# Linear attention with a gated recurrence: normalising output units two behind, another order for the last attention tile and steps 4 and 5, low state parts on GpSimd

## What was changed

Output units 6, 7 and 8 get other PSUM banks, and TensorE waits there for the residual additions of units 2 and 3 instead of for the last gate tanhs. On every engine the calls behind the seven full periods are put in another order: ScalarE runs the tanhs of later units ahead of the normalisations of earlier ones, VectorE normalises two units behind, the products and additions of attention tile 7 come ahead of those of gate step 5 and 6, and the low state parts of steps 9 and 10 go from VectorE to GpSimd.

```diff
--- before.py
+++ after.py
@@ -153,7 +153,8 @@
         small = ps_ctx[:, 1, 2 * DZ:3 * DZ]
 
         g_bank = [ps_x1[:, 0:H * D], ps_q[:, 0:H * D]]
-        unit_bank = [ps_k[:], ps_q[:], ps_ctx[:, 0, :], ps_ctx[:, 1, :], ps_x1[:], ps_k[:], ps_f[:], ps_i[:], ps_c[:]]
+        unit_bank = [ps_k[:], ps_q[:], ps_ctx[:, 0, :], ps_ctx[:, 1, :], ps_x1[:], ps_k[:], ps_ctx[:, 0, :],
+                     ps_ctx[:, 1, :], ps_f[:]]
 
 
         kq_in, vo_in, gate_in, out_in = sem("kq_in"), sem("vo_in"), sem("gate_in"), sem("out_in")
@@ -321,9 +322,15 @@
             reciprocal_root(6)
             reciprocal_root(7)
             state_low(5)
+            state_low(7)
             state_low(6)
-            state_low(7)
-            for u in range(len(UNITS)):
+            state_low(9)
+            second_root(0)
+            second_shift(0)
+            second_root(1)
+            second_shift(1)
+            state_low(10)
+            for u in range(2, len(UNITS)):
                 second_root(u)
                 second_shift(u)
 
@@ -464,11 +471,11 @@
                 if u == 5:
                     pe.wait_ge(w_ok, 1)
                 if u == 6:
+                    pe.wait_ge(w_ok, 3)
+                if u == 7:
+                    pe.wait_ge(w_ok, 4)
+                if u == 8:
                     pe.wait_ge(f_ok, len(STEPS))
-                if u == 7:
-                    pe.wait_ge(i_ok, len(STEPS))
-                if u == 8:
-                    pe.wait_ge(c_ok, len(STEPS))
                 pe.wait_ge(x1c_ok, T if u >= 3 else UNITS[u][0] + UNITS[u][1])
                 for j, (t, c) in enumerate(blocks(u)):
                     nc.tensor.matmul(ps[:, j * D:(j + 1) * D], x1_cols[:, t, c], wout[:, 0],
@@ -583,44 +590,45 @@
                     x1_turned(b)
 
 
+            keys_x(7)
             gates_x(5)
-            keys_x(7)
-            gate_s(0, 5)
             key_values(7)
-            gate_s(1, 5)
-            gate_s(2, 5)
+            gates_s(5)
             context(7)
             gates_x(6)
             gates_s(6)
             x1_turned(6)
-
             out_x(0)
             gates_x(7)
             gates_s(7)
             x1_turned(7)
             out_x(1)
-
             gates_x(8)
             gates_s(8)
             gates_x(9)
             gates_s(9)
+            out_s(0)
             out_g(0)
-            out_s(0)
+            gates_x(10)
             add_g(1)
-            gates_x(10)
+            gates_s(10)
             out_x(2)
-            gates_s(10)
             add_g(2)
             gates_x(11)
             out_x(3)
             gates_s(11)
             add_g(3)
             out_x(4)
+            out_x(5)
             out_s(4)
             out_g(1)
-            for u in range(5, len(UNITS)):
-                out_x(u)
-                add_g(u)
+            out_x(6)
+            add_g(5)
+            add_g(6)
+            out_x(7)
+            add_g(7)
+            out_x(8)
+            add_g(8)
 
         @block.scalar
         def _(act):
@@ -722,41 +730,42 @@
                     x1_high(b)
 
             state_high(4)
+            xk_copy(7)
             x1_whole(5)
-            xk_copy(7)
             gates_tanh(5)
             gates_tanh(6)
             x1_high(6)
-
             state_high(5)
             x1_whole(6)
             gates_tanh(7)
+            x1_high(7)
+            state_high(7)
             state_high(6)
-            x1_high(7)
-
-            state_high(7)
+            gates_tanh(8)
             x1_whole(7)
-            gates_tanh(8)
             gates_tanh(9)
+            out_tanh(0)
             g_high(0)
-            out_tanh(0)
             state_high(9)
             out_tanh(1)
             gates_tanh(10)
+            out_tanh(2)
+            state_high(10)
             normalise(0)
-            state_high(10)
-            out_tanh(2)
-            normalise(1)
             gates_tanh(11)
             out_tanh(3)
-            normalise(2)
+            normalise(1)
             out_tanh(4)
             g_high(1)
+            normalise(2)
+            out_tanh(5)
+            out_tanh(6)
             normalise(3)
+            out_tanh(7)
+            normalise(4)
+            out_tanh(8)
             for u in range(5, len(UNITS)):
-                out_tanh(u)
-                normalise(u - 1)
-            normalise(len(UNITS) - 1)
+                normalise(u)
 
         @block.vector
         def _(dve):
@@ -868,12 +877,6 @@
                 kept_state(k)
                 new_state(k)
                 next_state(k)
-
-            def state_low(k):
-                dve.wait_ge(shi_ok[k], 1)
-                t, part = STEPS[k][0], columns(k)
-                nc.vector.tensor_tensor(s_lo[:, t % 2, part], state(t)[:, part], s_hi[:, t % 2, part].bitcast(F32),
-                                        ALU.subtract).then_inc(slo_ok[k], 1)
 
             def attention_end(b):
 
@@ -937,22 +940,27 @@
                     new_state(t)
                     reciprocal_z(a)
                     next_state(t)
-                if b >= 1:
+                if b >= 1 and a < FULL_PERIODS - 1:
                     x1_low(b)
 
 
-            attention_end(6)
+            residual(6, range(H, C), y_small_ok)
+            x1_low(5)
+            residual(6, range(H), y_ok)
+            dve.wait_ge(y_ok, 7)
+            dve.wait_ge(y_small_ok, 7)
+            statistics(6)
+            variance(6)
             key_values(7)
+            kept_state(5)
             normalise(6)
-            kept_state(5)
+            reciprocal_z(7)
+            attention_end(7)
             new_state(5)
-            reciprocal_z(7)
             next_state(5)
-            attention_end(7)
+            x1_low(6)
+            normalise(7)
             step(6)
-            x1_low(6)
-
-            normalise(7)
             step(7)
             x1_low(7)
 
@@ -992,20 +1000,18 @@
 
             step(8)
             step(9)
+            second_residual(0)
             g_low(0)
-            second_residual(0)
             second_statistics(0)
             second_variance(0)
-            state_low(9)
             second_residual(1)
             second_statistics(1)
             second_variance(1)
             step(10)
-            second_normalise(0)
-            state_low(10)
             second_residual(2)
             second_statistics(2)
             second_variance(2)
+            second_normalise(0)
             second_normalise(1)
             step(11)
             second_residual(3)
@@ -1016,12 +1022,16 @@
             g_low(1)
             second_statistics(4)
             second_variance(4)
+            second_residual(5)
+            second_statistics(5)
+            second_variance(5)
             second_normalise(3)
-            for u in range(5, len(UNITS)):
+            for u in range(6, len(UNITS)):
                 second_residual(u)
                 second_statistics(u)
                 second_variance(u)
-                second_normalise(u - 1)
+                second_normalise(u - 2)
+            second_normalise(len(UNITS) - 2)
             second_normalise(len(UNITS) - 1)
 
 # ---- launch: one core; the host only packs and transposes
```

More of the change, by code:

```diff
@@ L733, in _ @@
             gates_tanh(7)
-            state_high(6)
             x1_high(7)
             state_high(7)
+            state_high(6)
+            gates_tanh(8)
             x1_whole(7)
-            gates_tanh(8)
             gates_tanh(9)
+            out_tanh(0)
             g_high(0)
-            out_tanh(0)
             state_high(9)
@@ L939, in _ @@
                     next_state(t)
-                if b >= 1:
+                if b >= 1 and a < FULL_PERIODS - 1:
                     x1_low(b)
-            attention_end(6)
+            residual(6, range(H, C), y_small_ok)
[5 more added lines that the diff above has]
+            variance(6)
             key_values(7)
+            kept_state(5)
             normalise(6)
-            kept_state(5)
+            reciprocal_z(7)
+            attention_end(7)
             new_state(5)
-            reciprocal_z(7)
             next_state(5)
-            attention_end(7)
-            step(6)
             x1_low(6)
             normalise(7)
+            step(6)
             step(7)
```

## What the kernel has to compute

```python
# x: (8, 512, 128) float32
Q = elu(x @ Wq.T + bq) + 1
K = elu(x @ Wk.T + bk) + 1
V = x @ Wv.T + bv
KV = einsum('bnd,bne->bde', K, V)
Z = einsum('bnd,bd->bn', Q, K.sum(axis=1) + 1e-6)
x = layernorm(x + (einsum('bnd,bde->bne', Q, KV) / Z[..., None]) @ Wo.T + bo)

c = in_c                                   # state, (512, 128)
for t in range(8):                         # the first axis of x is time here
    f = sigmoid(x[t] @ wf.T + c @ uf.T + bf)
    i = sigmoid(x[t] @ wi.T + c @ ui.T + bi)
    g = tanh(x[t] @ wc.T + c @ uc.T + bc)
    c = f * c + i * g
h = tanh(x @ wo.T + c @ uo.T + bo)         # the last state is added to all t
out = layernorm(x + h)
```

## The kernel as it stood

| what | value |
|---|---|
| time, median of 3 runs | 109.23 us |
| the profiled execution's own time | 109.29 us |
| its span | 107.5 us |
| mean granted TensorE clock | 0.964 |
| PE busy | 91.6 us (85%) |
| DVE busy | 83.3 us (77%) |
| ACT busy | 65.2 us (61%) |
| POOL busy | 41.8 us (39%) |
| stretch 90 to 95 us: PE, DVE, ACT, POOL busy | 4.44, 4.42, 3.48, 2.38 us |
| stretch 95 to 100 us: PE, DVE, ACT, POOL busy | 1.62, 3.88, 3.45, 2.59 us |
| stretch 100 to 107.5 us: PE, DVE, ACT, POOL busy | 0.00, 3.03, 2.70, 2.71 us |

### Profiler output for the unedited kernel

The page is one execution under the profiler, slowest core; times in us unless marked ns, Lnnn a source line. Parts: engine busy times, 40 slices in busy tenths (PEclk is TensorE's granted clock), DMA queues, the critical chain, the costliest instruction groups (busy, mean ns, idle before and its releaser), DMA issues.

```text
span 107.5 us, 1913 instructions
## 1 busy us (share of the span) xinstructions
PE 91.6 (85%) x611; PEld 78.8 (73%) x611; DVE 83.3 (77%) x236; ACT 65.2 (61%) x134; POOL 41.8 (39%) x61
## 2 busy tenths in 40 slices
PE   6989998799999999999999799988998997990000
PEld 5858987388689788888988689977998996880000
DVE  3353679989999986895899969976359989969560
ACT  2375780494876766575596623756565797685721
POOL 2014768136174092075048230424001715445740
PEclk9999999999999999999999999999999999999555
DMA  2879993000000000000000000000000032232232
GB/s 47 276 243 406 383 386 149 0 6 3 0 0 0 0 0 6 3 0 0 0 0 0 6 0 0 3 0 6 0 0 0 0 101 98 94 107 98 98 114 82
DMA packets 5269, 7.30 MB, mean 68 GB/s; under 512 B 491, under 2 KB 3084, under 8 KB 5260
## 3 DMA queue, kind: packets, MB, share of 16 engines
q1 hardware_dynamic: 4828, 6.85, 17.9%
q10 hardware_dynamic: 432, 0.33, 1.1%
HBM read 5.08 MB, written 2.10 MB: 67 GB/s over the span
## 4 chain that ended last, share of the span: by engine, by line
PE 58%; DVE 23%; ACT 9%; issue 4%; POOL 3%; POOLq 0%; DVEq 0%; ACTq 0%
PE ps_ctx L366 7%; PE ps_k L347 6%; PE ps_ctx L386 5%; PE ps_q L357 5%; ACT x L674 4%; PE ps_f L336 3%; DVE stats L974 3%; DVE x L817 3%; DVE x L966 3%; POOL rstd L280 3%; DVE s L864 2%; PE ps_x L397 2%; PE ps_ctx L376 2%; PE ps_f L420 2%; DVE new L857 2%
## 5 line engine op out<-in xcount | busy, mean ns | idle before, releaser
L293 POOL TENSOR_TENSOR s_lo<-s,s_hi 128x512 fp32r<-128x512 f32 (+1 forms) x8 | 8.1, 1010 | 23.2 <-ACT s_hi L660 23.2
L280 POOL TENSOR_TENSOR rstd<-var_eps,minus_half 128x4 f32<-128x4 f32 (+1 forms) x9 | 9.5, 1054 | 16.2 <-DVE var_eps L982 16.2
L674 ACT ACTIVATE x<-x,shift,rstd 128x128 f32<-128x128 f32 x23 | 9.8, 485 | 5.8 <-POOL shift L287 5.8
L275 POOL TENSOR_TENSOR rstd<-var_eps,minus_half 128x4 f32<-128x4 f32 x8 | 8.7, 1084 | 11.6 <-DVE var_eps L811 11.3
L817 DVE TENSOR_SCALAR x<-x,stats,rstd 128x128 f32<-128x128 f32 x32 | 11.7, 426 | 0.0
L650 ACT ACTIVATE th_f<-ps_f,half_b 128x256 f32<-128x256 f32 (+1 forms) x11 | 5.9, 532 | 7.3 <-PE ps_f L443 7.1
L266 POOL TENSOR_TENSOR k_pair<-k_rows 128x256 f32<-128x256 f32 x8 | 6.3, 788 | 8.9 <-DVE k_rows L839 8.9
L366 PE MATMUL ps_ctx<-k_rows,x_rows 128*128 128x128 f32 x64 | 8.7, 279 | 0.8 <-DVE x L828 0.5
L366 PEld LDWEIGHTS ps_ctx<-k_rows,x_rows 128*128 128x128 f32 x64 | 8.0, 191 | 1.9 <-issue 1.6
L683 ACT ACTIVATE x_hi<-ps_x 128x512 fp32r<-128x512 f32 x8 | 4.8, 598 | 7.3 <-PE ps_x L397 7.3
L828 DVE SCALAR_TENSOR_TENSOR x<-ps_ctx,z_inv,x_rows 128x128 f32<-128x128 f32 x32 | 9.0, 343 | 0.1
(11 more groups left out here) (181 smaller groups left out, 278.6 us busy)
## 6 DMA issues: line engine op xcount, KB each, us to landing
x_cols<-xt SPq DMA_DIRECT2D x8, 256.0 KB, 7.1
x_rows<-x SPq DMA_DIRECT2D x8, 256.0 KB, 7.2
out<-x SPq DMA_DIRECT2D x7, 256.0 KB, 2.2
wgate<-w_gate SPq DMA_DIRECT2D x1, 384.0 KB, 6.8
out<-x SPq DMA_DIRECT2D x2, 128.0 KB, 1.7
wkq<-w_kq ACTq DMA_DIRECT2D x1, 131.0 KB, 3.4
wvo_in<-w_vo_in ACTq DMA_DIRECT2D x1, 128.0 KB, 3.3
wout<-w_out SPq DMA_DIRECT2D x1, 128.0 KB, 6.8
```

The lines of the kernel that those rows point to most:

```text
L275: nc.gpsimd.tensor_tensor(rstd[:, b], var_eps[:, b], minus_half[:], ALU.pow).then_inc(rstd_ok, 1)
L280: nc.gpsimd.tensor_tensor(part_of(rstd, u, T), part_of(var_eps, u, T), minus_half[:, 0:nt * H].rearrange("p (t c) -> p t c", c=H), ALU.pow ...
L674: nc.scalar.activation(x1[:, t, c], x1[:, t, c], ACT.Identity, bias=shift[:, t, c:c + 1], scale=rstd[:, T + t, c:c + 1]).then_inc(y2_act_o ...
```

## On the chip

Faster: a run takes 2.4% less time than it did.

The changed kernel takes 106.95 us, the median of four runs (106.8 to 107.14), where the kernel before took 109.29 us (109.09 to 109.52, four runs). The medians differ by 2.3 us. The ratio of the runs, which isn't the quotient of these two medians, is 0.9755 with a 95% interval of 0.9719 to 0.979, which is a gain of 2.7 us (2.3 to 3.1). 107.2 us had been forecast.

The account below looks back on a forecast made before the run. The prediction took the tail to be bound by a loop over three engines, and VectorE's load after the change. Gains of 1.4 + 0.2 + 0.4 = 2.0 us gave 107.2 us, with 8 chances in 10 for 106.0 to 108.4.

Parts of the forecast that it names:

- What bound the end: The nine microseconds after TensorE's last matmul: bound by a loop over three engines, 4.81 us for two units.
- Units 6 and 7: Output units in the tail: with tanhs ahead of normalisations they cost 3.4 us instead of 4.81, saving 1.4 us.
- Units 4 and 5: Output units ahead of unit 6: the forecast named only unit 5, saving some 0.2 us more.
- Steps 10 and 11: TensorE's waits of 0.29 and 0.65 us, filled by gate products and unit 5's input product: 0.4 us gained.
- The product of unit 4 pushed back: On TensorE, unit 5's input product is longer than its gap and delays unit 4's state product; no size given.
- The attention tile: The reordered attention tile: about nothing gained, since TensorE is nearly full there.
- The way to a slower kernel: Step 10's low state part behind unit 1's root on GpSimd, 1 us later; attention tile another: 109.9 us, slower 0.04.
- The sum, 2.0 us: Whole kernel: 1.4 for units 6 and 7, 0.2 for unit 5, 0.4 for steps 10 and 11, hence 107.2 us.

Follow-up runs that it names:

- the first four experiments: Kernel before with new order of ScalarE's tail, VectorE's tail, or both; changed kernel with old attention order: ratios 0.974, 0.9987, 0.976, 0.9725.

## Looking back

### Why the prediction was right, and what in it was mis-sized

The prediction was 107.2 us and the kernel takes 106.95 us; the main cause was the one named, and the terms were not all of the right size.

- **What bound the end.** The prediction said that the last nine microseconds were a loop over three engines: residual addition and statistics on VectorE, root on GpSimd, normalisation on ScalarE, and behind that the tanh that the residual addition two units later waits for. That is the main cause, and it is shown. With nothing but ScalarE's tanhs moved ahead of its normalisations the kernel before took 107.1 us, a ratio of 0.974 (0.9685 to 0.9794), as much as the whole change with 0.9755. With a multiplication in place of the root the kernel before gained 2.1 us, as much as the three roots on its chain had become shorter (0.8, 0.8 and 0.5 us); the changed kernel gained about 0.4. A tanh with its input ready did wait behind a normalisation without its shift: the tanh of unit 5 started at 94.80 us behind a normalisation that had idled 0.97 us, and its product had been finished at 93.90. The Trainium skill says on the page "PSUM — Partial Sum Buffer", section "Engine vs sequencer instructions", that the queues of ScalarE, VectorE and GpSimd are strictly first in, first out. The trace agrees with that rule.
- **Units 6 and 7, forecast 1.4 us.** The time from the residual addition of unit 6 to that of unit 8 fell from 4.81 to 3.23 us, 1.6 us. The forecast of VectorE's load, 2.0 us for a full and 1.4 for a half unit, was 1.91 and 1.32 in the trace.
- **Units 4 and 5, forecast 0.2 us.** This is the term that was mis-sized. The prediction counted one round of the loop, from unit 6 to unit 8, and for unit 5 only its distance to unit 6, which fell from 2.17 to 1.92 us as forecast. But the loop had gone round once before: the chain that ended last ran from the residual addition of unit 4 over its root and its normalisation to the tanh of unit 6. From unit 4 to unit 6 it took 5.24 us and takes 4.15, which is 1.1 us where the sum had 0.2. The missing 0.8 us lie between units 4 and 5 (3.07 us before, 2.23 after), where the tanh of unit 5 stood behind a normalisation that waited 0.97 us for its shift.
- **Steps 10 and 11, forecast 0.4 us gained from filled gaps on TensorE.** From the state of step 9 to the last state it took 9.76 us (80.27 to 90.03) and takes 9.14 (80.54 to 89.68), 0.6 us less. The gap of 0.29 us on TensorE was filled, and a wait of 0.27 us for the low state part on GpSimd came in its place. That the filled gap was what helped isn't shown, and the traces speak against it: in step 10 the forget gate's tanh now ended at 83.50 us, but VectorE took it up only at 84.82 (84.89 before). What helped step 11, by the traces, is that one normalisation of output units instead of two stands ahead of its gate tanhs on ScalarE: the forget gate's tanh started at 88.22 us where its product had been done at 87.57, and now starts at 87.85, with the product done at 87.81. That is the same cause as in the tail; it wasn't tried alone.
- **The product of unit 4 pushed back, as the prediction had said.** The last state came 0.35 us earlier, 0.95 us if the two traces are laid on each other at the last unchanged transposes (0.33 of that was there at the state of step 9 already). More than half of it was lost again, since the input product of unit 5 stands ahead of the state product of unit 4: the residual addition of unit 4 started at 92.55 us instead of 92.33, which is 0.38 us earlier once the traces are laid on each other.
- **The attention tile, forecast about nothing.** With its old order put back the changed kernel took 106.83 us, ratio 0.9725 (0.9662 to 0.9788), no slower than with the new one. TensorE's wait where this part begins grew from 0.78 us, for the gate products, to 1.44 us, for the products of keys and inputs that stand first now, and later waits shrank.
- **The way to a slower kernel**, the low state part behind a root on GpSimd, cost 0.27 us on TensorE, not one microsecond: that root had ended at 86.10 and the state part, which started at 86.63, had waited for its high part from ScalarE and not for GpSimd.
- **VectorE's normalisation two units behind**, which gives the change its name, is worth nothing that could be measured: with it alone the kernel took 109.55 us, ratio 0.9987 (0.9951 to 1.0023). The prediction put the gain on ScalarE's tanhs, which was right.
- **The sum, 2.0 us.** With the traces laid on each other the gain is 0.4 us up to unit 4, 1.1 from there to unit 6 and 1.6 on to unit 8, 3.1 us in all. That the measured time, 2.3 us less by the medians, lies so near the forecast is in part luck: the profiled execution of the changed kernel came to the unchanged transposes 0.6 us later than that of the kernel before, which is no part of the change.

Between the start of the unchanged transposes of attention tile 5 and the start of the last normalisation the traces show this, one execution each:

| kernel | us | less than before |
|---|---|---|
| before | 45.64 | |
| before, VectorE's tail alone new | 45.53 | 0.11 |
| before, ScalarE's tail alone new | 43.08 | 2.56 |
| before, both tails new | 42.93 | 2.71 |
| changed, attention order put back | 42.86 | 2.78 |
| changed | 42.58 | 3.06 |
| before, cheap root | 43.52 | 2.12 |
| changed, cheap root | 42.01 | 3.63 |

These single executions hint that all of the change outside the two tails is worth about 0.35 us, 0.28 of it the attention order. The timed comparisons don't resolve that, so it stays open.

### What to carry to other kernels

When several engines each idle for parts of a microsecond in a tail, follow one dependency round through their queues until it comes back to the same kind of instruction; the length of that round divided by the units in it is the rate, and it can be far above the busiest engine's load per unit (2.4 us against 1.6 here). Work that no other engine's arithmetic waits for, such as a final normalisation, belongs behind every piece in the same queue that feeds another engine. When a round is found, walk it back along the chain that ended last to the first unit it touches before summing the gain; here that was unit 4, and the round from 4 to 6 held the 0.8 us that the forecast lacked.

### What the runs showed that was not expected

Before any change takes effect the executions differ by up to 1.2 us: the transposes of attention tile 5 start at 59.01 us in one profile and at 60.22 in another. The difference between the traces of before and after is there from the first key products on, eight matmul records that take 1.05 us in one and 1.74 us in the other. They show two paces. In the trace of the changed kernel these 128x128 products start 0.21 us apart (4.62 to 5.89 us), in that of the kernel before 0.11 us apart (4.42, 4.53, 4.64 us), and those of the next tile are 0.11 us apart in both. So TensorE still ran at half its later pace in one execution where it had sped up in the other, although the profile gives the granted clock as full (1.00) there in both. It follows no edit: the same records took 1.06 us in the kernel with only ScalarE's order of the tail changed and 1.91 us in the one with both orders changed. The times of the kernel before spread as well, from 109.19 to 110.34 us in the 13 runs beside the first four experiments. What sets the moment of the change of pace wasn't tried. A difference of half a microsecond between two single profiles of this kernel should be read only after they are laid on each other at a place that neither kernel changes.
